# Second feed-forward layer: its norm, half of its transposes and part of its router logits placed into the last rounds of the delta rule

### Which function is being tuned?

```python
def _layernorm(x, axis=-1, eps=1e-05):
    m = jnp.mean(x, axis=axis, keepdims=True)
    v = jnp.var(x, axis=axis, keepdims=True)
    return (x - m) / jnp.sqrt(v + eps)
...
def _L0_ffn_ref(x, gate_w, w_gate, w_up, w_down, shgate_w, shw_gate, shw_up, shw_down):
    xf = x.reshape(-1, d)
    logits = jnp.einsum('td,ed->te', xf.astype(jnp.float32), gate_w)
    probs = jax.nn.softmax(logits.astype(jnp.float32), axis=-1)
    weights, indices = jax.lax.top_k(probs, K)
    ...
    h = jax.nn.silu(g) * u
    out = jnp.einsum('teh,ehd,te->td', h.astype(jnp.float32), w_down.astype(jnp.float32), combine.astype(jnp.float32))
    sgate = jax.nn.sigmoid(xf @ shgate_w)[:, None]
    sh = jax.nn.silu(xf @ shw_gate) * (xf @ shw_up) @ shw_down
    out = out + (sgate * sh).astype(jnp.float32)
...
x = x + _L0_attn_a_ref(_layernorm(x, axis=-1), ...)
x = x + _L0_ffn_ref(_layernorm(x, axis=-1), ...)
x = x + _L0_attn_b_ref(_layernorm(x, axis=-1), ...)
x = x + _L0_ffn_ref(_layernorm(x, axis=-1), ...)
```

### What was edited?

The statistics are taken for tiles 0 to 5 and 6 to 13 inside tail round 1, and the reciprocal root of those 14 tiles early in tail round 2; what remains after the last sum is the same chain of small operations for two tiles. The norm of seven batches is applied in tail round 2. In tail round 3 TensorE turns batch 0 between two steps of the walk, and batches 1 to 3, with the logits of batches 0 to 2, behind the last chunk output; they go through banks 2 and 3 instead of 0 and 1. After the last sum there remain the norm of batch 7, the transposes of batches 4 to 7 and the logits of batches 3 to 7. ScalarE's copy of batch 4 stands behind its wait for the last statistics (ln_done), and VectorE's copy of batch 5 behind its norm of batch 7. The normed rows, their transposes and the working buffers of the second layer get places of their own in the arena, the down weights of the routed experts (wde) another place, and their load now waits for the last sum into x. Both feed-forward layers use the functions; only the second (rep 1) has its work moved. Left out below are the places where a buffer merely gets the index [rep].

```diff
@@ -138,7 +138,7 @@
         ffnw = [ffn_weights(carve(NGU), carve(NSG), carve(NWD), carve(NSD)),
-                ffn_weights(rest[:, 0:NGU], rest[:, NGU:NGU + NSG], arena[:, 0:NWD], rest[:, NGU + NSG:NGU + NSG + NSD])]
+                ffn_weights(rest[:, 0:NGU], rest[:, NGU:NGU + NSG], arena[:, 19600:19600 + NWD], rest[:, NGU + NSG:NGU + NSG + NSD])]
         after_ffn_weights = used["arena"]
@@ -161,15 +161,22 @@
         used["arena"] = after_ffn_weights
-        eh, ehT = view(carve(4 * P), "p (a n) -> p a n", a=2), view(carve(4 * P), "p (a k n) -> p a k n", a=2, k=2)
...
+        eh, ehT, eg, xsT, xs, ys, sact, shid = ([] for n in range(8))
+        for rep in (1, 0):
+            used["arena"] = (after_ffn_weights, 4240)[rep]
+            eh.insert(0, view(carve(4 * P), "p (a n) -> p a n", a=2))
...
         st6 = view(carve(NTILE * 6, "small"), "p (i n) -> p i n", i=NTILE)
-        mu, var, dmu, rs, nmr, m1, m2, mw = (view(carve(NTILE), "p (i n) -> p i n", n=1) for c in range(8))
+        lnst = sb("lnst", [P, 5 * NTILE])
+        mu, var, dmu, rs, nmr = (view(lnst[:, c * NTILE:(c + 1) * NTILE], "p (i n) -> p i n", n=1) for c in range(5))
+        m1, m2, mw = (view(carve(NTILE), "p (i n) -> p i n", n=1) for c in range(3))
         lg = view(carve(NTILE * 16), "p (i n) -> p i n", i=NTILE)
@@ -179,9 +186,11 @@
         xna_xTa = carve(NTILE * (2 * D + 1))
-        xna = view(xna_xTa[:, 0:NTILE * (D + 1)], "p (i n) -> p i n", i=NTILE)
-        xTa = view(xna_xTa[:, NTILE * (D + 1):], "p (k n) -> p k n", k=KD)
-        yg = view(xna_xTa[:, 0:2 * NTILE * D], "p (i c n) -> p i c n", i=NTILE, c=2)
+        xna = [view(z[:, 0:NTILE * (D + 1)], "p (i n) -> p i n", i=NTILE) for z in (xna_xTa, arena[:, :])]
+        xTa = [view(z, "p (k n) -> p k n", k=KD) for z in (xna_xTa[:, NTILE * (D + 1):], arena[:, 11408:11408 + NTILE * D])]
+        HALF_YG = NTILE * D
+        yg = [[view(z, "p (i c n) -> p i c n", i=NTILE // 2, c=2) for z in two] for two in
+              ((xna_xTa[:, 0:HALF_YG], xna_xTa[:, HALF_YG:2 * HALF_YG]), (arena[:, 0:HALF_YG], arena[:, 11408:11408 + HALF_YG]))]
         ones = carve(P)
@@ -743,6 +752,7 @@
         HT, YB = (5, 6), (4, 7)
+        TURN, AHEAD = (TA, (2, 3)), 4
@@ -754,30 +764,32 @@
-        def stats_dve(dve, steps, rep):
-
-            for i in range(NTILE - TT, NTILE):
+        def stats_dve(dve, steps, rep, lo, hi, part, taken):
+
+            for i in range(taken, hi):
                 ins = nc.vector.bn_stats(st6[:, i, :], x[:, i, :])
-            steps.link(ins)
-            nc.vector.tensor_tensor(mu, st6[:, :, 1:2], st6[:, :, 4:5], ALU.add)
-            nc.vector.tensor_tensor(dmu, st6[:, :, 1:2], st6[:, :, 4:5], ALU.subtract)
-            steps.link(nc.vector.tensor_tensor(var, st6[:, :, 2:3], st6[:, :, 5:6], ALU.add))
-            nc.vector.tensor_scalar(mu, mu, 0.5, None, ALU.mult)
-            nc.vector.tensor_scalar(var, var, 1.0 / D, LN_EPS, ALU.mult, ALU.add)
-            steps.link(nc.vector.scalar_tensor_tensor(dmu, dmu, 0.25, dmu, ALU.mult, ALU.mult))
-            steps.link(nc.vector.tensor_tensor(var, var, dmu, ALU.add))
-            rsqrt(steps, nc.vector, rs, var, dmu)
-            nc.vector.scalar_tensor_tensor(nmr, mu, -1.0, rs, ALU.mult, ALU.mult).then_inc(ln_done, 1)
-            dve.wait_ge(ln_done, rep + 1)
-
-        def apply_dve(dve, b):
-
-            nc.vector.tensor_scalar(xna[:, 2 * b, 0:D], x[:, 2 * b, :], mu[:, 2 * b, 0:1], rs[:, 2 * b, 0:1],
+            if taken < hi:
+                steps.link(ins)
+            st, mu_, var_, dmu_, rs_, nmr_ = (z[:, lo:hi, :] for z in (st6, mu, var, dmu, rs, nmr))
+            nc.vector.tensor_tensor(mu_, st[:, :, 1:2], st[:, :, 4:5], ALU.add)
+            nc.vector.tensor_tensor(dmu_, st[:, :, 1:2], st[:, :, 4:5], ALU.subtract)
+            steps.link(nc.vector.tensor_tensor(var_, st[:, :, 2:3], st[:, :, 5:6], ALU.add))
+            nc.vector.tensor_scalar(mu_, mu_, 0.5, None, ALU.mult)
+            nc.vector.tensor_scalar(var_, var_, 1.0 / D, LN_EPS, ALU.mult, ALU.add)
+            steps.link(nc.vector.scalar_tensor_tensor(dmu_, dmu_, 0.25, dmu_, ALU.mult, ALU.mult))
+            steps.link(nc.vector.tensor_tensor(var_, var_, dmu_, ALU.add))
+            rsqrt(steps, nc.vector, rs_, var_, dmu_)
+            nc.vector.scalar_tensor_tensor(nmr_, mu_, -1.0, rs_, ALU.mult, ALU.mult).then_inc(ln_done, 1)
+            dve.wait_ge(ln_done, part)
+
+        def apply_dve(dve, rep, b):
+
+            nc.vector.tensor_scalar(xna[rep][:, 2 * b, 0:D], x[:, 2 * b, :], mu[:, 2 * b, 0:1], rs[:, 2 * b, 0:1],
                                     ALU.subtract, ALU.mult).then_inc(xn_dve, 1)
-        def apply_act(act, b):
-
-            nc.scalar.activation(xna[:, 2 * b + 1, 0:D], x[:, 2 * b + 1, :], ACT.Identity, bias=nmr[:, 2 * b + 1, 0:1],
+        def apply_act(act, rep, b):
+
+            nc.scalar.activation(xna[rep][:, 2 * b + 1, 0:D], x[:, 2 * b + 1, :], ACT.Identity, bias=nmr[:, 2 * b + 1, 0:1],
                                  scale=rs[:, 2 * b + 1, 0:1]).then_inc(xn_act, 1)
@@ -789,19 +801,19 @@
                 at_least(pe, xa_dve, NBATCH // 2 * rep + b // 2)
-            t2 = bank(TA[b % 2], "p (k n) -> p k n", k=KD)
+            t2 = bank(TURN[rep][b % 2], "p (k n) -> p k n", k=KD)
             for t in range(TT):
                 for k in range(KD):
-                    ins = nc.tensor.transpose(t2[:, k, t * P:(t + 1) * P], xna[:, 2 * b + t, k * P:(k + 1) * P], ident[:, :])
+                    ins = nc.tensor.transpose(t2[:, k, t * P:(t + 1) * P], xna[rep][:, 2 * b + t, k * P:(k + 1) * P], ident[:, :])
             ins.then_inc(xa_ps, 1)
         def turned_act(act, rep, b):
             act.wait_ge(xa_ps, NBATCH * rep + b + 1)
-            nc.scalar.activation(xTa[:, :, b * T:(b + 1) * T], bank(TA[0], "p (k n) -> p k n", k=KD), ACT.Copy).then_inc(xa_act, 1)
+            nc.scalar.activation(xTa[rep][:, :, b * T:(b + 1) * T], bank(TURN[rep][0], "p (k n) -> p k n", k=KD), ACT.Copy).then_inc(xa_act, 1)
         def turned_dve(dve, rep, b):
             dve.wait_ge(xa_ps, NBATCH * rep + b + 1)
-            nc.vector.tensor_copy(xTa[:, :, b * T:(b + 1) * T], bank(TA[1], "p (k n) -> p k n", k=KD)).then_inc(xa_dve, 1)
+            nc.vector.tensor_copy(xTa[rep][:, :, b * T:(b + 1) * T], bank(TURN[rep][1], "p (k n) -> p k n", k=KD)).then_inc(xa_dve, 1)
@@ -1051,11 +1063,13 @@
             wgu, wsgu, wde, wds = w
-            for b in range(NBATCH):
+            for b in range(0 if rep == 0 else AHEAD, NBATCH):
                 turn_all_pe(pe, rep, b)
                 if b:
                     logits_pe(pe, rep, b - 1)
             logits_pe(pe, rep, NBATCH - 1)
+            if rep:
+                pe.wait_ge(w_ffn2, 3 * 16)
             units = 3 * NBATCH
@@ -1066,6 +1080,8 @@
             pe.wait_ge(tei_done, rep + 1)
+            if rep:
+                pe.wait_ge(w_ffn3, 16)
             packed = [nc.tensor.value_load(tei[0:1, c:c + 1], min_val=0, max_val=(1 << 24) - 1) for c in range(5)]
@@ -1083,12 +1099,17 @@
             nc.vector.memset(cnt[1][:, 0:E, :], 0.0)
-            nc.vector.memset(eh[:, :, HID:], 0.0)
-            stats_dve(dve, steps, rep)
-            for b in range(NBATCH):
-                apply_dve(dve, b)
-                if b % 2 == 1 and b >= 3:
-                    turned_dve(dve, rep, b - 2)
+            nc.vector.memset(eh[rep][:, :, HID:], 0.0)
+            if rep == 0:
+                stats_dve(dve, steps, rep, 0, NTILE, 1, NTILE - TT)
+                for b in range(NBATCH):
+                    apply_dve(dve, rep, b)
+                    if b % 2 == 1 and b >= 3:
+                        turned_dve(dve, rep, b - 2)
+            else:
+                stats_dve(dve, steps, rep, NTILE - TT, NTILE, 3, NTILE - TT)
+                apply_dve(dve, rep, NBATCH - 1)
+                turned_dve(dve, rep, NBATCH - 3)
             turned_dve(dve, rep, NBATCH - 1)
@@ -1114,11 +1135,15 @@
         def ffn_layer_act(act, rep):
-            act.wait_ge(ln_done, rep + 1)
-            for b in range(NBATCH):
-                apply_act(act, b)
-                if b % 2 == 0 and b >= 2:
-                    turned_act(act, rep, b - 2)
+            act.wait_ge(ln_done, 2 * rep + 1)
+            if rep == 0:
+                for b in range(NBATCH):
+                    apply_act(act, rep, b)
+                    if b % 2 == 0 and b >= 2:
+                        turned_act(act, rep, b - 2)
+            else:
+                turned_act(act, rep, AHEAD)
+                apply_act(act, rep, NBATCH - 1)
             turned_act(act, rep, NBATCH - 2)
@@ -1155,11 +1180,11 @@
                     sp.wait_ge(dst_done, LOADS * rep + max(m - 2, 0))
-                sp.dma_start(xs[:, 3 * (m % 3):3 * (m % 3) + 3, :], rows[:, 3 * m:3 * m + 3, :]).then_inc(xs_in[m % 3], 16)
+                sp.dma_start(xs[rep][:, 3 * (m % 3):3 * (m % 3) + 3, :], rows[:, 3 * m:3 * m + 3, :]).then_inc(xs_in[m % 3], 16)
```

(101 more changed lines are left out.)

### Where does the old version spend its time?

One profiled execution on the slowest core, in us unless ns is written; L12 is line 12 of the kernel. 1 busy time (PEld: TensorE's weight loads), 2 busy tenths in 40 slices (PEclk: granted clock), 3 DMA queues, 4 the chain that ended last, 5 costly groups with the idle time before them and its releaser, 6 DMA issues. The chain is left out here.

```text
span 1922.0 us, 37266 instructions
## 1 busy us (share of the span) xinstructions
PE 1702.6 (89%) x10900; PEld 1428.7 (74%) x10900; DVE 1285.5 (67%) x3780; ACT 916.3 (48%) x3071; POOL 953.0 (50%) x2159
## 2 busy tenths in 40 slices
PE   2898979996658999999999999999999998879994
PEld 1666658775447888888887888888888876768773
DVE  3787754233786888878877878888878873334334
ACT  1777741232536456456555555555555542321231
POOL 1666623332175575566466466457457455104332
PEclk9999979998688999999999999999999998869997
DMA  9600001333011111211211211211211111301334
GB/s 267 200 0 0 1 1 50 103 102 137 3 26 28 29 39 46 42 39 32 45 37 33 45 37 32 45 37 36 50 26 39 48 30 48 139 1 61 99 110 166
DMA packets 147832, 110.97 MB, mean 58 GB/s; under 512 B 109184, under 2 KB 129024, under 8 KB 146880
## 3 DMA queue, kind: packets, MB, share of 16 engines
q1 hardware_dynamic: 140832, 90.13, 17.6%
q0 software_dynamic: 6816, 18.65, 2.7%
HBM read 79.61 MB, written 34.26 MB: 59 GB/s over the span
## 5 line engine op out<-in xcount | busy, mean ns | idle before, releaser
L1358 DVE SCALAR_TENSOR_TENSOR arena<-bank,convw,arena 128x255 f32<-128x255 f32 (+2 forms) x768 | 328.1, 476 | 14.4 <-ACT arena L1348 5.2
L1334 PE MATMUL bank<-xT,big 128*128 128x256 f32 x1024 | 247.4, 387 | 3.3 <-issue 2.2
L1618 POOL TENSOR_TENSOR arena<-arena 128x126 f32<-128x126 f32 (+22 forms) x496 | 177.5, 358 | 79.8 <-DMA arena<-in_eye 44.4
L1334 PEld LDWEIGHTS bank<-xT,big 128*128 128x128 f32 x1024 | 191.8, 194 | 27.0 <-issue 2.6
L1620 POOL TENSOR_TENSOR arena<-arena 128x126 f32<-128x126 f32 (+22 forms) x496 | 184.2, 371 | 38.8
L1348 ACT ACTIVATE arena<-bank,convw 128x256 f32<-128x256 f32 x256 | 105.5, 467 | 166.4 <-PE bank L1334 166.3
L724 POOL TENSOR_TENSOR arena<-arena,rsums 128x512 f32<-128x512 f32 x128 | 130.7, 1042 | 90.8 <-DVE rsums L551 90.8
L1764 POOL TENSOR_TENSOR arena<-arena,small 128x1024 f32<-128x1024 f32 x32 | 60.9, 1902 | 211.3 <-DVE small L1756 210.2
L1036 POOL DMA_INDIRECT ys_rows<-arena,dsti x78 | 75.3, 966 | 145.2 <-ACT arena L1044 141.3
L665 ACT ACTIVATE arena<-bank,negmax 128x256 f32<-128x256 f32 x256 | 117.8, 472 | 54.4 <-DVE negmax L545 53.6
L1500 PE MATMUL bank<-big,xT 128*128 128x256 f32 x512 | 126.1, 389 | 0.0
(11 more groups left out here) (318 smaller groups left out, 4304.8 us busy)
## 6 DMA issues: line engine op xcount, KB each, us to landing
wout<-in_wout SPq DMA_DIRECT2D x32, 512.0 KB, 4.2
arena<-xs_rows SPq DMA_DIRECT2D x26, 385.5 KB, 3.3
arena<-ys_rows SPq DMA_DIRECT2D x16, 512.0 KB, 7.2
arena<-u_blocks SPq DMA_DIRECT2D x32, 256.0 KB, 3.8
xs_rows<-in_zero SPq DMA_DIRECT2D x1, 5011.5 KB, 47.8
arena<-in_wde SPq DMA_DIRECT2D x2, 2048.0 KB, 17.6
big<-in_wqkv SPq DMA_DIRECT2D x1, 4096.0 KB, 20.9
u_blocks<-arena SPq DMA_DIRECT2D x128, 32.0 KB, 1.7
```

The costliest lines, as they stand in the source:

```text
L1334: ins = nc.tensor.matmul(b[:, j, :], wqkv[:, k, w0 + j * P:w0 + (j + 1) * P], xT2[:, par, k, :], start=(k == 0), stop=(k == KD - 1))
L1358: ins = nc.vector.scalar_tensor_tensor(y[:, j, back:], b[:, j, 0:T - back], convw[:, 2 * p + s, 2 * e + j, TAPS - 1 - back:TAPS - back], y ...
L1618: psteps.link(nc.gpsimd.tensor_tensor(t, Yb[:, 0:nt, k:k + 1].to_broadcast([P, nt, w]), Ub[:, k, k + 1:].unsqueeze(1).to_broadcast([P, nt, ...
```

### How long did it take before?

| | before |
| --- | --- |
| median of 3 runs | 1922.87 us (1922.48 to 1922.98) |
| profiled execution | 1923.8 us, span 1922.0 us |
| PE busy | 1702.6 us (89%) |
| DVE busy | 1285.5 us (67%) |
| ACT busy | 916.3 us (48%) |
| POOL busy | 953.0 us (50%) |
| tail, rounds 2 and 3 and last projection | about 1644 to 1702.8 us of the span |
| norm, transposes and logits of the second feed-forward | 1702.8 to 1729.4 us |
| shared expert of the second feed-forward | 1729.4 to 1795.8 us |
| routed experts, and the rows' way back | 1795.8 to 1922.0 us |

### What did the forecast say?

Bound behind the last sum into x: one serial chain, small VectorE operations, then TensorE alone at clock 0.50. 12.3 + 0.7 - 0.5 = 12.5 us gives 1910.4 us; 0.4 us for the clock gives 1910.0 us, range 1906.5 to 1913.5 us.

### Did it help?

Faster: a run takes 0.83% less time than it did.

| | before | after |
| --- | --- | --- |
| median | 1922.67 us (1921.79 to 1922.98, 4 runs) | 1906.49 us (1904.25 to 1909.29, 4 runs) |
| ratio | 1 | 0.9917, 95% interval 0.9900 to 0.9934 |
| profiled execution, span | 1923.8 us, 1922.0 us | 1906.04 us, 1904.2 us |

What follows compares the result with a forecast made beforehand.

Steps and rivals of the forecast that it cites:

- The head's saving: Between the last projection and the shared expert: the shared expert starts 12.3 us sooner, and everything behind it moves along.
- The small VectorE chain behind the last statistics keeps its length: Behind the last sum into x: the small VectorE operations take as long as before, costing per operation, not per tile.
- What moved fits into gaps: Tail rounds: VectorE idles 4.9 us against about 3.9 us of small operations; TensorE idles 7.6 us against 7.4 us.
- The fear that three batches of transposes and logits: Before TensorE's last transposes: three batches of 2.46 us at the low clock, 7.4 us, fit tightly into 7.6 us idle.
- The five statistics behind each of two tail rounds leave the chain: End of tail rounds 1 and 2: statistics of 1.71 us leave the chain, counted 0.7 us for both; collisions take 0.5 us.
- the clock may give another microsecond or two: Before the last projection, where TensorE no longer idles: another microsecond or two from the clock, counted as 0.4 us.
- The sum: Whole kernel: 12.3 us from the head, plus 0.7 for statistics, less 0.5 for collisions, is 12.5 us, giving 1910.4 us.
- The forecast gain of 12.9 us: Whole kernel: the 12.5 us summed from head, statistics and collisions, with 0.4 us more for the clock; 1910.0 us forecast.

### Why was the prediction right, and what it undersized?

The main cause of the gain is the head, the stretch between the last output projection and the shared expert: a chain of small VectorE operations, then TensorE alone at the half clock. It went from 26.67 to 14.57 us. With nothing turned ahead, and all else as in the changed kernel, it took 24.38 us and the kernel 1917.05 us against 1907.45 us for the changed kernel, measured again beside it. With the new buffers alone the kernel took 1922.86 us, as before (1922.64 us).

- **The head's saving, forecast as 12.3 us: right.** 12.10 and 12.09 us were measured in two traces. It was built from four batches' logits and two batches' transposes, 4 x 1.51 + 2 x 0.95 = 7.9 us, and a wait for ScalarE's copy behind the last statistics. All of that is in the chain: the copy starts at 1703.42 us, as the last small operation ends, and TensorE's work follows from 1704.07 us. Two small errors cancel in part: that work took 8.49 us, since the first logits took 1.87 us and the last two batches 3.21 us together, and it began 0.26 us sooner behind the projection than counted, since the small operations were 0.3 us shorter.
- **The small VectorE chain behind the last statistics keeps its length: right, to 0.3 us.** Its 21 operations took 3.93 us for 16 tiles and 3.61 us for two. The Trainium skill says in VectorE: DVE Perf Modes, "The TRN2 errata — SBUF-src ops pay a fixed extra latency per instruction", that there is a fixed cost for each instruction on such operands. The trace agrees: a step on 16 elements took 0.17 to 0.19 us and one on 2 elements 0.15 to 0.17 us.
- **What moved fits into gaps: right.** VectorE's 4.93 us gap in a tail round had 0.61 us left. The fear that three batches of transposes and logits (7.4 us at the half clock) would be tight before the last transposes was too dark: in the first trace they ran at a granted clock of 1.00 and were done with 2.58 us to spare. In the second trace the last 2.56 us of them ran at 0.51, and 1.45 us were left.
- **The five statistics behind each of two tail rounds leave the chain, "I count 0.7 us for both, and take 0.5 us back for collisions": undersized, and gained in one round only.** The tail won 1.65 us in the first pair of traces and 1.28 us in the second trace of the changed kernel. Its last round gave 1.55 and 1.57 us of it; the two rounds before it together took 59.69 and 60.08 us against 59.79 us, so they gave nothing clear. The wait that the statistics added was 0.3 us, about as counted, but a fall of the granted clock went with it: with the statistics moved and everything else left in place, the clock in the last round's state matmuls was 1.00 in place of 0.58 and 0.72, and the round took 21.87 in place of 23.42 us. I priced an idle gap on TensorE by its own length and not by the clock of the matmuls behind it.
- **"the clock may give another microsecond or two" before the last projection, counted as 0.4 us: not borne out.** With transposes and nine-column logits in the gap, the last norm to the projection's end took 9.26 and 9.74 us, against 8.99 us before and 8.14 and 8.15 us in two traces without turns in the gap. The granted clock over the last transposes and the projection was 0.64 and 0.60 with turns in the gap, 0.75 and 0.66 in two traces without, so filling the gap with such work did not raise it. The four traces without turns fall into two pairs: 8.14 and 8.15 us with the statistics moved, 8.99 and 8.96 us with them where they were. Why the clock comes back sooner in the first pair was not tried.
- **The sum.** 12.10 + 1.65 - 0.27 us and 0.93 us behind the head make 14.4 us; by the second trace it is 12.09 + 1.28 - 0.75 + 0.38 = 13.0 us. The medians say 16.2 and 15.2 us, with intervals of 12.7 to 19.2 us and 12.1 to 17.1 us (ratio times 1922.7 us). The forecast gain of 12.9 us lies within both intervals, at their low end, and the median of 1906.49 us at the very edge of the forecast range; 1907.45 us, from the second set of runs, lies inside it. That the forecast is 3.3 and 2.3 us short of the two medians has only in part a known cause, the statistics. The traces before and after lie 17.8 us apart, and the rest of that, 3.39 us, is ahead of the tail in unchanged code. With the new buffers alone 2.33 us of it appeared with no gain in the median (the profiled execution before, 1923.8 us, was itself 1.2 us above its kernel's median of 1922.64 us), and 2.7 us come from one dip of the clock at a loop boundary, which is in five of the six traces and not in the first one after the change. Whether 1 or 2 us of the medians' difference come from the change by a way that these traces don't show stays open: one kernel's runs spread over 5 to 7 us.

### What carries over to other kernels?

Before a serial head, look for what needs only data that is ready, and put it at those places of the in-order lists where an engine already waits; the gain is the head's own durations, and it holds to a tenth of a microsecond. Price a small delay ahead of a TensorE burst with the clock that the burst is granted and not with the delay alone: a start 0.3 us later went with a round 1.55 us longer here. Before a difference is put down to a change, look whether it lies in the stretch that was changed; 3.4 of 17.8 us did not.

### What was not expected of the hardware?

Between the last projection and the shared expert, transposes and nine-column matmuls keep TensorE busy all the time, and the granted clock stays at 0.50: 20 us of it before, 17.78 us with nothing turned ahead, 8.49 us after. After the change it was still 0.50 in the first 3.4 us of the shared expert's 256-column matmuls, and 0.94 in the 4 us behind them. The low clock isn't bound to these instructions: before the last projection they ran at 1.00 in the first trace after the change, behind the walk's matmuls, and eight nine-column matmuls took 0.96 us there in place of 1.51 us. The Trainium skill says in TensorE: Matmul & The Clock Gate, "Part 4: PE-mode transpose", that transposes do not count as TensorE activity in the way that matmuls do. The traces agree so far as the clock stays low through them, and show it with narrow matmuls mixed in; which of the two kinds keeps the clock down was not tried apart.
